# Writing the softmax's exponentials back over the scores in PSUM, and normalising from there into SBUF

## The diff under test

The exponential of pairs 1 to 16 is written to the PSUM bank that held the scores. The normalisation reads it there and writes `probs`. The wait for the transposes of the pair before (`t_done`) moves from ScalarE's exponential to VectorE's normalisation. TensorE overwrites a score bank after the normalisation of the pair before (`probs_ready`), in place of its exponential (`exp_done`).

```diff
--- before.py
+++ after.py
@@ -455,10 +455,8 @@
 
             def exps(n, h):
 
-                if n:
-                    act.wait_ge(t_done, 2 * n)
                 act.wait_ge(shift_ready, heads_before(n) + h + 1)
-                nc.scalar.activation(probs[:, h], scores_ps[:, h], ACT.Exp, bias=shift[:, n % 2, h:h + 1],
+                nc.scalar.activation(scores_ps[:, h] if n else probs[:, h], scores_ps[:, h], ACT.Exp, bias=shift[:, n % 2, h:h + 1],
                                      scale=SCALE if n else SCALE0, accum_out=z[:, n % 2, h:h + 1]).then_inc(exp_done, 1)
 
             def bias_exps(n):
@@ -677,8 +675,9 @@
                 s = n % 2
                 link(nc.vector.tensor_tensor(zsum[:, s], z[:, s], eb[:, s], ALU.add))
                 link(nc.vector.reciprocal(rz[:, s], zsum[:, s]))
+                dve.wait_ge(t_done, 2 * n)
                 for h in range(2):
-                    nc.vector.tensor_scalar(probs[:, h], probs[:, h], rz[:, s, h:h + 1], None, ALU.mult).then_inc(probs_ready, 1)
+                    nc.vector.tensor_scalar(probs[:, h], scores_ps[:, h], rz[:, s, h:h + 1], None, ALU.mult).then_inc(probs_ready, 1)
                     if between and h == 0:
                         between()
                 nc.vector.tensor_tensor(wb[:, s], eb[:, s], rz[:, s], ALU.mult).then_inc(wb_ready, 1)
@@ -927,7 +926,7 @@
                 elif bank == C and l:
                     pe.wait_ge(c_lo, last)
                 elif bank == S0 or l and bank == S1:
-                    pe.wait_ge(exp_done, heads_before(last + 1))
+                    pe.wait_ge(probs_ready, 2 * last) if l else pe.wait_ge(exp_done, heads_before(last + 1))
                 product(key_ps[bank], [(lambda s, c=c: w_part(n, s, WK)[:, c, h * DH:(h + 1) * DH], lambda s, c=c: cT[:, s, c])
                                        for c in range(DC)]).then_inc(k_done, 1)
 
@@ -957,7 +956,7 @@
                 l, i = layer_of(n)
                 for h in heads:
                     if n:
-                        pe.wait_ge(exp_done, heads_before(n) - 1 + h if n > 1 else 1)
+                        pe.wait_ge(exp_done, 1) if n == 1 else pe.wait_ge(probs_ready, 2 * n - 3 + h)
                         if i == 0:
                             wait_bank_keys(l, (S0, S1)[h])
                     else:
```

## The computation

```python
# x: (4, 256, 256), ctx: (4, 512, 256)
x = x + alpha * softmax((x @ wq.T) @ (ctx @ wk.T).T / sqrt(256)) @ (ctx @ wv.T) @ wo.T
for layer in (1, 2):
    h = layer_norm(x)
    q, k, v = h @ wq + bq, ctx @ wk + bk, ctx @ wv + bv        # 16 heads of 128
    k, v = concat(k, bias_k), concat(v, bias_v)                 # 513 rows
    x = x + (softmax(q @ k.T / sqrt(128)) @ v) @ wo + bo
x = x + gelu(layer_norm(x) @ w_fc1 + b_fc1) @ w_fc2 + b_fc2
```

## Where the time went without the edit

| | before |
|---|---|
| median of 2 runs | 251.28 us (250.81 to 251.76) |
| the profiled execution, its own time | 250.81 us |
| span of its slowest core, core 0 | 249.3 us |
| spans of the other cores | 243.3 to 247.9 us |
| TensorE matmul busy | 222.6 us (89%) |
| VectorE busy | 189.1 us (76%) |
| ScalarE busy | 143.8 us (58%) |
| GpSimd busy | 127.4 us (51%) |
| chain that ended last | PE 70%, DVE 14%, issue 9%, ACT 3%, DMA 2% |
| mean granted TensorE clock, core 0 | 0.932 |

### One profiled run, no edit

The page is one execution under the profiler, slowest core; times in us unless marked ns, Lnnn a source line. Parts: engine busy times, 40 slices in busy tenths (PEclk is TensorE's granted clock), DMA queues, the critical chain, the costliest instruction groups (busy, mean ns, idle before and its releaser), DMA issues.

```text
span 249.3 us, 5418 instructions; the slowest of 8 cores (243.3 to 249.3 us)
## 1 busy us (share of the span) xinstructions
PE 222.6 (89%) x1410; PEld 199.6 (80%) x1410; DVE 189.1 (76%) x381; ACT 143.8 (58%) x302; POOL 127.4 (51%) x114
## 2 busy tenths in 40 slices
PE   6899979599699999995996999969997999979595
PEld 3799758499599999994885789959977999978495
DVE  1535768879999887889748798999899568884632
ACT  3557727267568586865445466666875375833342
POOL 1074775539757685349305663576585345251400
PEclk9769979799979999999799999997997699979999
DMA  5969942462636524452000078352320202000000
GB/s 139 308 249 280 275 156 98 134 249 87 173 104 182 177 88 149 137 183 84 0 4 0 4 256 246 108 170 88 147 88 0 87 1 84 4 0 0 0 3 21
DMA packets 9244, 28.43 MB, mean 114 GB/s; under 512 B 1152, under 2 KB 1920, under 8 KB 9216
## 3 DMA queue, kind: packets, MB, share of 16 engines
q1 hardware_dynamic: 9216, 28.10, 35.0%
HBM read 27.96 MB, written 0.13 MB: 113 GB/s over the span
## 4 chain that ended last, share of the span: by engine, by line
PE 70%; DVE 14%; issue 9%; ACT 3%; DMA 2%; DVEq 1%; SPq 0%; POOL 0%; ACTq 0%; POOLq 0%
PE cmix_ps L1016 15%; PE scores_ps L884 14%; PE g_ps L884 8%; PE x_ps L1027 7%; PE pT_ps L989 6%; PE q_bank L884 6%; DVE cT_raw L681 4%; PE pT_ps L884 4%; PE cmix_ps L884 3%; DMA raw_vo<-weights 2%; ACT cT_raw L461 1%; DVE softmax_stats L678 1%; PE pT_ps L1189 1%; PE q_bank L910 1%; PE x_ps L884 1%
## 5 line engine op out<-in xcount | busy, mean ns | idle before, releaser
L327 POOL TENSOR_TENSOR w_kq_parts<-raw_kq,w_kq_parts 128x1024 fp32r<-128x1024 f32 x18 | 43.4, 2414 | 36.6 <-ACT w_kq_parts L433 36.6
L327 POOL TENSOR_TENSOR w_vo_parts<-raw_vo,w_vo_parts 128x1024 fp32r<-128x1024 f32 x18 | 43.4, 2415 | 25.4 <-ACT w_vo_parts L433 25.4
L1016 PE MATMUL cmix_ps<-probsT,c_parts 128*128 128x256 f32 x384 | 53.3, 298 | 0.0
L1016 PEld LDWEIGHTS cmix_ps<-probsT,c_parts 128*128 128x128 f32 x384 | 51.6, 207 | 0.2
L476 ACT ACTIVATE probsT<-pT_ps 128x512 fp32r<-128x512 f32 (+1 forms) x34 | 18.6, 584 | 24.0 <-PE pT_ps L989 23.7
L989 PE MATMUL pT_ps<-ident,cT_raw 128*128 128x128 f32 x132 | 20.3, 286 | 13.0 <-DVE x L718 8.1
L989 PEld LDWEIGHTS pT_ps<-ident,cT_raw 128*128 128x128 f32 x132 | 15.4, 145 | 16.9 <-issue 16.4
L461 ACT ACTIVATE cT_raw<-scores_ps,softmax_stats 128x512 f32<-128x512 f32 x33 | 22.7, 689 | 10.3 <-DVE softmax_stats L668 8.5
L659 DVE TENSOR_REDUCE softmax_stats<-scores_ps 128x1 f32<-128x512 f32 x33 | 22.5, 681 | 2.4 <-PE scores_ps L884 2.2
L690 DVE TENSOR_TENSOR probsT<-pT_ps,probsT 128x512 fp32r<-128x512 f32 (+1 forms) x34 | 21.4, 667 | 1.8 <-ACT probsT L476 1.1
L347 POOL TENSOR_TENSOR bias_products<-q_rows,pair_rows_sb 128x256 f32<-128x256 f32 x16 | 13.6, 847 | 17.2 <-DVE q_rows L635 17.1
(11 more groups left out here) (131 smaller groups left out, 443.8 us busy)
## 6 DMA issues: line engine op xcount, KB each, us to landing
raw_vo<-weights SPq DMA_DIRECT2D x19, 512.0 KB, 3.6
raw_kq<-weights SPq DMA_DIRECT2D x18, 512.0 KB, 5.9
pair_rows_sb<-pair_rows SPq DMA_DIRECT2D x16, 384.0 KB, 4.7
raw_kq<-weights SPq DMA_DIRECT2D x2, 256.0 KB, 4.1
cT_raw<-cT SPq DMA_DIRECT2D x1, 512.0 KB, 7.6
c_raw<-c_rows SPq DMA_DIRECT2D x1, 512.0 KB, 4.3
stage_bias<-stage_bias_rows SPq DMA_DIRECT2D x3, 128.0 KB, 4.8
xT_raw<-xT SPq DMA_DIRECT2D x1, 128.0 KB, 2.1
```

Source lines behind the costliest of these rows:

```text
L327: nc.gpsimd.tensor_tensor(wS[half][:, s, LO], raw[half][:, n % RAW_SLOTS], wS[half][:, s, HI].bitcast(F32), ALU.subtract).then_inc(w_lo[ha ...
L1016: ins = nc.tensor.matmul(cmix_ps[:, j], cS[:, s, c, j * P:(j + 1) * P], probsT[:, part, c], start=(c == 0 and (part, s) == (HI, LO)), stop ...
```

## Measured

New time over old: 1.0466, so slower.

| | before | after |
|---|---|---|
| median | 251.49 us (249.26 to 255.01, 12 runs) | 265.26 us (260.61 to 266.85, 13 runs) |
| ratio | 1 | 1.0466, 95% interval 1.0409 to 1.0523 |
| profiled execution, slowest core's span | 250.81 us, core 0: 249.3 us | 264.24 us, core 4: 262.7 us |
| median of the eight spans (mean of the middle two) | 246.4 us | 257.3 us |
| TensorE / VectorE / ScalarE busy | 222.6 / 189.1 / 143.8 us | 225.3 / 191.6 / 143.3 us |

A forecast was written before the change was run, and what follows sets the result against it. TensorE, 89% busy and 70% of the chain of waits, was taken to set the pace; nine full losses of 1.1 us and some small change, about 10.5 us, on 251.3 gave 262, predicted as 261.5 us, 8 in 10 between 255.5 and 267.

The forecast's parts named there:

- Released by the normalisation, at 14 hand-offs: Score banks: release moves from the end of the exponential to the end of the normalisation, 14 times, seven in each layer.
- No gain from freeing ScalarE's exponential of its wait for the transposes: ScalarE's queue: no freedom gained, since earlier instructions there already wait for the same transposes; no size given.
- Scores late by 1.1 to 1.2 us at a full hand-off: Head 0's scores on TensorE: begin 1.1 us late in the step without stored keys, 1.2 us late with them.
- Two passes out of PSUM: VectorE's normalisation reading PSUM: about 1.3 us for two passes, against 0.88 us for two back-to-back before.
- Nine full losses of 1.1 us, three masked, 10.5 us in all: 14 hand-offs: about three masked by TensorE's old 2.03 us idling, a few slightly late, nine full losses; about 10.5 us.
- the output product behind the blocked scores goes late too: TensorE's queue, step with stored keys: the output product queued behind the late scores is delayed as well; no separate size.
- Long waits of the SBUF pass may go: VectorE's normalisation: the 669 ns mean in SBUF holds a few long waits that PSUM reads may avoid, 7 us in all.
- The strongest rival: Normalisation from PSUM loses 7 us of long waits, most hand-offs shrink to half: near 254 us; within 2% given 0.16.

## Afterwards

### Why the prediction was right, and what in it was not

**The cause.** The kernel became 4.66% slower (1.0409 to 1.0523) because TensorE may overwrite the scores only after VectorE has normalised them, where the end of ScalarE's exponential was enough before. This happens at 14 hand-offs, in which the two score banks go over from one pair of heads to the next. The kernel before with that wait alone, and everything else in SBUF as it was, took 264.29 us, ratio 1.0474 (1.0341 to 1.0608): the whole loss, as far as that interval tells. The forecast was 261.5 us, between 255.5 and 267, from this mechanism; 265.26 us was measured.

**Released by the normalisation, at 14 hand-offs: right.** The trace has exactly 14 such waits, 23.7 us in all. With head 0's scores held until both of VectorE's passes were over, one pass of about 0.7 us more, these waits grew by 9.8 us, every one of them by 0.54 us or more, and the kernel took 278.83 us. So every hand-off was already waiting for this release.

**No gain from freeing ScalarE's exponential of its wait for the transposes: right.** The exponentials wait for the shift by the maximum (8.5 us before, 6.9 us after), and no list of waits, before or after, has one for the transposes at the exponential or at the normalisation.

**Scores late by 1.1 to 1.2 us at a full hand-off: too small.** Two passes out of PSUM were put at 1.3 us and took 1.41 us (746 ns each against 485 ns median in SBUF), and the scores were expected 0.78 us behind the start of the first pass and came 1.0 to 1.1 us behind it (once 1.26 us). Where they had begun 0.33 us (step without stored keys) and 0.40 us (with stored keys) ahead of that pass, they began 1.00 and 1.11 us behind it: later by 1.33 and 1.51 us.

**Nine full losses of 1.1 us, three masked, 10.5 us in all: the sum was near, its parts were not, and that is in part luck.** The forecast took a late start as a net loss and counted steps. The trace shows a gross wait of 23.7 us, minus 11.7 us of old waits that vanished: 12.0 us net. Put the forecast's way, 14 late starts of 1.15 us are 16 us, and three masked ones 3.5 us. Both are far too small, and the two errors offset each other: the forecast knew the old waits of TensorE that came after a tiny multiply of 2.30 us on VectorE (8.1 us in four), but not those for the normalisation itself (4.3 us in three), and it priced neither at its length. On the other side, five hand-offs cost some 2.6 us in idle time and not 1.2 us. The forecast had said that the output product behind the blocked scores goes late too. With the scores put behind that product these five waits fell to 1.54 us each, all of them together from 23.7 to 17.4 us, and the ratio from 1.0466 to 1.0382 (1.0316 to 1.0447). Why 1.54 us and not 1.2 us remain was not isolated.

**Long waits of the SBUF pass may go: right, but smaller than the rival needed.** The strongest rival had the kernel end near 254 us, because 7 us of such waits would go and most hand-offs shrink to half. The long waits did go: none of the 32 passes took over 752 ns. But the reads from PSUM are slower, and the group's busy time rose from 20.3 to 22.7 us. With the normalisation read from PSUM and the old release, for 14 of 16 pairs and with other data than the exponentials, the kernel took 248.13 us, ratio 0.9882 (0.9769 to 0.9994), a gain of about 3 us. This exchange is the likely reason that the changed kernel is no slower than the one with the late release alone: TensorE's listed waits, averaged over the cores, are 35.5 and 35.8 us in the two.

**Not foreseen: the clock of the slowest core.** Averaged over the eight cores the clock took nothing: TensorE's busy time is 219.5 us before and 219.6 us after. But on the slowest core after, core 4, the last stage (the MLP, which the change does not touch) ran at a granted clock of 0.60. Stretches of that core, with PE busy, PEld, DVE, ACT and POOL busy, then PEclk, DMA share and GB/s. After:

```profile
137.50:242.20 104.70, 88.65 (x584) 78.84 (x584) 85.61 (x170) 57.02 (x126) 51.31 (x47) 0.95 0.28 76
242.20:262.70 20.50, 17.83 (x81) 16.94 (x81) 3.91 (x10) 4.60 (x12) 0.00 (x0) 0.60 0.02 7
```

Before, the same core:

```profile
134.00:231.80 97.80, 88.65 (x584) 79.79 (x584) 82.02 (x170) 57.44 (x126) 51.88 (x47) 0.94 0.25 82
231.80:245.90 14.10, 11.53 (x81) 10.75 (x81) 3.91 (x10) 4.28 (x12) 0.00 (x0) 0.90 0.03 10
```

The second layer has the same 88.65 us of matmuls in 104.7 us in place of 97.8 us: that is the waits. The last stage went from 14.1 to 20.5 us with the same 81 matmuls: that is the clock of this core in this execution. Core 5 had a low clock there too; core 0 had 14.4 us there at 0.86 (13.0 us at 1.00 before). So the slowest core's 13.4 us more of span is not waits alone, while the median span's 10.9 us agrees with them. Whether the waits upstream make this stage's slow clock likelier was not tried.

### What to carry to other kernels

When a result is kept in the buffer of its input, ask first who writes that buffer next, and what then releases it: here one consumer more stood between the exponential and the next scores, and a pass that had run beneath the matmuls of the scores (2.91 us in a step without stored keys) came onto the path 14 times. Price such a move as new waits minus old waits that the slack dissolves, not as a count of late starts, and see what ready work stands behind the blocked instruction in an in-order queue.

### What the runs showed of the hardware

**VectorE's pass out of SBUF was at times held beside GpSimd, out of PSUM it was not.** The pass over 128x512 fp32 took 473/485/2627 ns (shortest, median, longest) from SBUF in the kernel before, and 740/746/752 ns from PSUM in the changed one:

```profile
L681 DVE TENSOR_SCALAR cT_raw<-cT_raw,softmax_stats x32: 473/485/2627, 44.7 to 217.1; 128x512 f32<-128x512 f32 x32
```

```profile
L680 DVE TENSOR_SCALAR cT_raw<-scores_ps,softmax_stats x32: 740/746/752, 41.7 to 225.2; 128x512 f32<-128x512 f32 x32
```

The Trainium skill, SBUF — State Buffer, section "SBUF: two separate sides", states that VectorE and GpSimd share a pair of ports as an exclusive lock for a whole instruction, taken by VectorE's two-port modes and its operations on two SBUF inputs; the traces agree, with two passes out of SBUF in 2.58 us beside 4.66 us of GpSimd (in the kernel with the late release alone) against two out of PSUM in 1.41 us beside 4.68 us. The Trainium skill, VectorE: DVE Perf Modes, section "Why PSUM operands drop a tier", says that fp32 from PSUM runs at the single rate; 746 against 485 ns agrees in direction.

**The tiny multiply is still held.** The 128x2 multiply behind the normalisation has two SBUF inputs. It takes 0.15 us where nothing holds it, took up to 2.30 us before, and ends with GpSimd's instruction after the change as well:

```profile
62.84 2.37 POOL L327 TENSOR_TENSOR w_kq_parts<-raw_kq,w_kq_parts 128x1024 fp32r<-128x1024 f32 x1 [1.23 <-ACT w_kq_parts L433]
63.34 1.17 PE L883 MATMUL scores_ps<-kS,qS 128*128 128x512 f32 x3 [2.76 <-DVE cT_raw L680]
63.41 1.82 DVE L683 TENSOR_TENSOR softmax_stats<-softmax_stats 128x2 f32<-128x2 f32 x1
```

**A low clock followed one of the waits.** Around that wait of 2.76 us, on core 4 of the changed kernel, columns as in the stretches above:

```profile
60.00:63.30 3.30, 0.58 (x6) 0.34 (x4) 3.02 (x6) 2.34 (x5) 2.07 (x3) 1.00 0.14 36
63.30:65.50 2.20, 2.16 (x9) 2.00 (x10) 1.92 (x2) 0.00 (x0) 1.95 (x2) 0.63 1.31 344
65.50:67.50 2.00, 2.00 (x9) 1.60 (x8) 1.60 (x3) 0.00 (x0) 1.37 (x3) 0.56 0.65 86
67.50:70.00 2.50, 2.50 (x24) 2.50 (x23) 1.88 (x6) 2.40 (x6) 0.00 (x0) 1.00 0.59 218
```

TensorE was busy for 0.58 of 3.3 us; after that the granted clock was near its lower level, 0.5 (1.2 GHz), for about 4 us and then full again. In that stretch the three matmuls of a score took 1.48 us, against 0.86 us at full clock elsewhere. Not every such wait was followed by this: the one at 75.65 us has matmuls of the usual length behind it. Nor is it new with the change: on core 4 of the kernel before, an old wait of 2.03 us ends at 65.70 us, and from 67.5 to 70.0 us the granted clock was 0.50.
